# Two score units in one step, Exp after the transpose, gains in the turned copy, a second token buffer, and one 512-column residual add

## The chip, the cores and the metric

The kernel runs on 8 cores of one Trainium2 chip, each on its own eighth of the batch, without exchange between cores. The metric is the device time of the slowest core in microseconds; the kernel before takes 385.81 us (median of 3 runs, 385.75 to 386.07).

## The reference, cut to what matters

Three transformer layers and one cross-attention layer, all in fp32. Per core 8 sequences of 128 tokens and 256 features.

```python
y = transformer_layer(1, ctx, ctx, ctx, True, P(0))       # layer 0, with feed-forward
x = transformer_layer(1, x, x, x, False, P(1))            # layer 1, without
x = transformer_layer(0, x, x, y, True, P(2))             # layer 2, keys from x, values from y
x = cross_attention(x, ctx)                               # 16 heads of 16, then a layer norm

def attention(q, k, v, ...):                              # 8 heads of 32; q and k share a weight
    scores = q @ k.T / sqrt(dk)
    sc = softmax(where(damb, scores, NEG)) * smb * damb
    dist = sqrt(clip((sum(sc) - cumsum(sc)) * |i - j|, 0))
    te = clip(exp(-softplus(gammas) * dist), 1e-5, 1e5)
    scores = where(smb & damb, scores * te, NEG)
    return softmax(scores) @ v                            # in layer 2 the first query gives zero

x = layernorm(query + concat @ oW.T + ob, ln1_g, ln1_b)
x = layernorm(x + relu(x @ w1.T + b1) @ w2.T + b2, ln2_g, ln2_b)     # layers 0 and 2
```

So each layer has two softmaxes per head, and a layer norm behind every output projection and feed-forward. The gumbel mask, the distances and the padding mask are prepared at the start.

## The kernel before, in words

A core's eight sequences are four groups of two (G = 2). For each group and layer the heads are split in two units: in the layers, a unit is four heads of both sequences; in the cross layer, it is eight of the sixteen heads of one sequence. A unit of a layer goes through these steps, each of them a function of the same name:

- scores (L841 on): four bias matmuls in bf16 (L859) and sixteen fp32 matmuls of 32 x 64 places (L873) write a `scores_ps` buffer of 128 x 1024. There are two such buffers, and units take them in turn. In the cross layer the bias is L863 and the four score matmuls are L883, with keys that `diag_blocks` (L675) has laid out in blocks with zeros.
- max1 (VectorE, L1224), exp1 (ScalarE, L1085, eight Exp, each with a sum over keys that is read by a second instruction), dist and x (VectorE, a scan L1233 and eight scaled products L1246), ln, root, effect (ScalarE, L1115 to L1125), scores2 (VectorE, L1259), which frees the score buffer, select (GpSimd, L1398), max2 (VectorE, L1267).
- exp2 (ScalarE, L1085 again: eight Exp on `X` in place, with sums), recip (VectorE, L1273), widen (GpSimd, L1415: the reciprocals spread to 128 columns), pt (TensorE transposes, L897; read from PSUM into `probs_f` by VectorE or ScalarE, L615), att (TensorE: two transposes of the widened reciprocals L915, then values, L919 and L926), spread (ScalarE copies the turned reciprocals, L1137) and a product on VectorE (L620).

A cross unit has scores, max1, exp1 (whose Exp goes straight from the score buffer to `XX` and is the softmax), recip, widen, pt (L901), att (L931, L936), spread.

Behind them: o (output projection, L947, with a bias row L822), sums (VectorE: residual add in two halves L1298, statistics L1305 and L1308, scaling by the gain L1311), dev (GpSimd: 1/sqrt), tok (VectorE, L1325: times that, plus the norm's bias), turn (TensorE transposes L955, copied by L622), then up (L827), half and down (L997), or the next layer's k, v, q. Projections to features are L827, to tokens L835.

An fp32 matmul stands as two records in the trace; a transpose and a bf16 matmul as one. `warm` steps (L1005) are matmuls on zeros.

The order on each engine is a table written by hand or by a planner (TENSOR_PLAN, SCALAR_PLAN, VECTOR_PLAN, POOL_PLAN); an entry like `2.scores.1.0` is group, step, layer and unit. Each engine runs its table strictly in order and waits on semaphores. TensorE's general results go to four PSUM banks by the table BANKS.

Of the kernel before, what the change touches and what calls it, by code (L numbers as in the profile page):

```python
# [57 lines left out]
V_COLS, K_COLS, UP_COLS = 2 * C, L * C, 2 * FC  # L58

NORMS = 6  # L60
ROWS = 7
O_ROWS, V2_ROW, DOWN_ROWS = (0, 1, 3, 6), 2, {0: 4, 2: 5}
# [3 lines left out]
UNIT_KINDS = ("scores", "diag", "max1", "exp1", "dist", "x", "ln", "root", "effect", "scores2", "select", "max2", "exp2",  # L66
# [5 lines left out]
TOKEN_SLOTS = {(0, 1): 1, (1, 1): 2, (2, 2): 2, (0, 2): 2}  # L72
# [15 lines left out]
    0.k.0 0.warm.1.7 0.scores.0.1 0.scores.0.0 0.v.1 0.v.0 0.k.1 1.k.0 1.warm.1.3 0.vx 0.kx 0.scores.1.0 0.fold  # L88
    2.warm.1.4 0.scores.1.1 0.pt.0.1.0 0.pt.0.1.1 3.warm.0.13 0.pt.0.0.0 4.warm.0.3 0.pt.0.0.1 1.k.1 0.att.0.1
    0.att.0.0 1.v.0 1.scores.0.0 0.o.0 1.scores.0.1 0.pt.1.0.0 0.pt.1.0.1 6.warm.2.8 0.turn.0.1 7.warm.3.5 0.up.0.2  # L90
    0.pt.1.1.0 0.up.0.1 0.pt.1.1.1 0.up.0.0 0.att.1.0 0.up.0.3 0.att.1.1 1.scores.1.0 0.o.1 1.v.1 1.scores.1.1
    1.pt.0.0.0 0.half.0 0.turn.1.1 1.pt.0.0.1 0.down.0 1.pt.0.1.0 1.pt.0.1.1 0.k.2 1.att.0.1 1.att.0.0 1.kx
    0.scores.2.0 2.k.1 1.o.0 0.scores.2.1 1.pt.1.0.0 2.k.0 0.turn.0.2 1.pt.1.1.0 1.pt.1.0.1 0.v.2 1.turn.0.1 1.att.1.0
    1.pt.1.1.1 1.up.0.1 1.up.0.3 1.att.1.1 2.scores.1.1 1.up.0.2 1.up.0.0 0.pt.2.0.0 2.scores.1.0 0.pt.2.0.1 1.half.0
    0.pt.2.1.0 0.pt.2.1.1 2.v.0 0.att.2.0 0.att.2.1 2.v.1 0.o.2 1.down.0 1.o.1 2.scores.0.0 2.pt.1.1.0 0.turn.2.1
    2.pt.1.1.1 2.scores.0.1 0.up.2.0 0.up.2.1 0.up.2.2 0.up.2.3 0.half.2 2.pt.1.0.0 2.pt.1.0.1 0.down.2 1.turn.1.1
    3.k.1 1.turn.0.2 1.k.2 0.turn.2.2 2.att.1.1 0.q 2.att.1.0 0.scores.3.1.0 0.scores.3.1.1 2.pt.0.0.0 2.pt.0.1.0
    2.pt.0.0.1 2.o.1 2.pt.0.1.1 2.att.0.0 0.pt.3.1.0.0 0.pt.3.1.0.1 0.scores.3.0.0 2.att.0.1 0.pt.3.1.1.0 0.pt.3.1.1.1
    0.scores.3.0.1 2.o.0 0.att.3.1.0 1.scores.2.1 0.pt.3.0.0.0 0.att.3.1.1 0.pt.3.0.0.1 1.scores.2.0 2.turn.0.1
    2.turn.1.1 0.pt.3.0.1.0 1.v.2 2.up.0.2 2.up.0.1 0.pt.3.0.1.1 2.k.2 2.up.0.3 0.att.3.0.0 0.att.3.0.1 2.scores.2.0  # L100
    2.up.0.0 1.pt.2.1.0 3.scores.1.1 1.pt.2.1.1 2.half.0 2.down.0 1.pt.2.0.0 1.pt.2.0.1 1.att.2.1 1.vx 3.v.1 1.att.2.0
    2.scores.2.1 1.o.2 3.k.0 2.turn.0.2 3.scores.1.0 3.v.0 2.pt.2.0.0 1.turn.2.1 2.v.2 2.pt.2.0.1 3.pt.1.1.0 1.up.2.1
    1.up.2.0 3.pt.1.1.1 1.up.2.2 1.up.2.3 2.att.2.0 3.scores.0.1 1.half.2 2.pt.2.1.0 2.pt.2.1.1 1.down.2 3.scores.0.0
    2.att.2.1 3.att.1.1 3.pt.1.0.0 3.pt.1.0.1 2.o.2 1.turn.2.2 3.att.1.0 1.q 0.o.3 2.turn.2.1 3.o.1 2.up.2.0 2.up.2.3
    2.up.2.1 2.up.2.2 2.half.2 2.down.2 3.pt.0.1.0 3.turn.1.1 1.scores.3.0.1 3.pt.0.0.0 3.pt.0.0.1 3.pt.0.1.1 3.k.2
    1.scores.3.0.0 3.att.0.0 3.att.0.1 3.scores.2.0 3.o.0 1.pt.3.0.1.0 1.pt.3.0.1.1 2.kx 3.scores.2.1 2.turn.2.2
    3.turn.0.1 1.pt.3.0.0.0 1.pt.3.0.0.1 3.up.0.0 3.up.0.2 3.up.0.1 3.up.0.3 3.half.0 3.down.0 1.att.3.0.0
    1.scores.3.1.0 1.scores.3.1.1 1.att.3.0.1 3.pt.2.1.0 3.turn.0.2 2.q 3.v.2 3.pt.2.1.1 3.pt.2.0.0 3.pt.2.0.1
    2.scores.3.1.1 3.att.2.1 3.att.2.0 1.pt.3.1.0.0 1.pt.3.1.1.0 1.pt.3.1.1.1 1.pt.3.1.0.1 3.o.2 1.att.3.1.0
    2.scores.3.1.0 1.att.3.1.1 2.scores.3.0.0 2.pt.3.1.1.0 3.turn.2.1 2.pt.3.1.1.1 1.o.3 3.up.2.0 3.up.2.2 3.up.2.1  # L110
    3.up.2.3 3.half.2 3.down.2 2.pt.3.1.0.0 2.pt.3.1.0.1 2.vx 2.scores.3.0.1 2.att.3.1.1 3.turn.2.2 3.kx 3.q
# [167 lines left out]
def of_cross(g, step):  # L279
    return not is_layer(step[1])  # L280
# [54 lines left out]
def check_reuse():  # L335
# [16 lines left out]
    for i in range(2):  # L352
        rule(lambda step: [("scores", u) for u in units[step[1]]], "k", chosen=lambda g, step: step[1] % 2 == i)
# [1146 lines left out]
```

## Time and profile before

| what | before |
|---|---|
| time, median of 3 | 385.81 us |
| the profiled execution's own time | 386.0 us |
| its span, slowest core | 384.3 us |
| TensorE, VectorE, ScalarE, GpSimd busy | 364.1, 341.9, 310.6, 107.5 us |
| chain that ended last, by engine | PE 48%, DVE 37%, ACT 7%, issue 4% |

Spans of the cores lie between 380.9 and 384.3 us, with a mean granted TensorE clock of 0.984 to 0.989. Busy time is the union of an engine's records; a record of TensorE ends later than the next one can start, so the time that a step of TensorE takes is read from one start to the next. The rows are shown further down.

### The profile page before, as it was taken

To read this page: it belongs to the slowest core of one execution; us is meant where nothing else is said; L and a number is where in the kernel's file an instruction comes from. 1 tells how busy PE (TensorE), PEld (TensorE's weight loads), DVE (VectorE), ACT (ScalarE), POOL (GpSimd) and SP (SyncE) were. 2 spreads that over 40 slices of the span, in tenths; PEclk is the share of its full clock that TensorE was granted. 3 is DMA by queue.
4 is the path that set the end of the run, shared out by engine and by line. 5 is a ranking of instruction groups with operands and counts; after the bars stand their busy time and mean duration, and the time that the engine had idled before them with its cause. 6 is when DMAs were issued, how large, how long until landed. Compare 5 with 4: busy or idle time off the path is not lost.

```text
span 384.3 us, 10051 instructions; the slowest of 8 cores (380.9 to 384.3 us)
## 1 busy us (share of the span) xinstructions
PE 364.1 (95%) x3544; PEld 276.8 (72%) x3544; DVE 341.9 (89%) x888; ACT 310.6 (81%) x1269; POOL 107.5 (28%) x236
## 2 busy tenths in 40 slices
PE   8599799999999999999999999999999999999992
PEld 4476476787778778866778788788778866787561
DVE  3789989999999999999999999899999888717883
ACT  4179989899999969889999999967878798274780
POOL 4003031323422061343211352330623242103421
PEclk9799989999999999999999999999999999999999
DMA  2899961040000100000000200000000000000001
GB/s 69 180 230 204 333 214 37 3 96 3 2 3 3 53 17 29 1 3 2 3 2 3 84 1 2 2 4 2 0 29 3 0 2 2 2 1 2 1 29 55
DMA packets 7756, 16.36 MB, mean 43 GB/s; under 512 B 3138, under 2 KB 3710, under 8 KB 6940
## 3 DMA queue, kind: packets, MB, share of 16 engines
q1 hardware_dynamic: 7004, 15.10, 13.8%
q10 hardware_dynamic: 704, 0.64, 0.8%
q8 instruction: 28, 0.46, 0.5%
q14 instruction: 20, 0.16, 0.1%
HBM read 14.66 MB, written 1.07 MB: 41 GB/s over the span
## 4 chain that ended last, share of the span: by engine, by line
PE 48%; DVE 37%; ACT 7%; issue 4%; DMA 1%; POOL 1%; SPq 0%; DVEq 0%; POOLq 0%; ACTq 0%
PE gen_ps L827 12%; DVE X L1246 7%; PE gen_ps L997 6%; PE gen_ps L947 5%; DVE E L1233 4%; PE gen_ps L835 4%; PE gen_ps L901 3%; PE scores_ps L883 3%; ACT X L1085 3%; DVE tok L1325 3%; DVE X L1259 3%; PE scores_ps L873 3%; DVE nm L1224 2%; DVE res L1298 2%; ACT E L1085 2%
## 5 line engine op out<-in xcount | busy, mean ns | idle before, releaser
L1085 ACT ACTIVATE X<-X,nm 128x128 f32<-128x128 f32 x192 | 69.2, 371 | 7.9 <-DVE nm L1268 7.7
L1085 ACT ACTIVATE E<-scores_ps,nm 128x128 f32<-128x128 f32 x192 | 67.3, 377 | 9.2 <-DVE nm L1224 9.0
L1398 POOL TENSOR_TENSOR X<-X,later_keys 128x256 f32<-128x256 f32 x48 | 35.3, 757 | 106.0 <-DVE X L1259 106.0
L827 PE MATMUL gen_ps<-f_buf,up_w 128*128 128x256 f32 x256 | 58.5, 382 | 0.2 <-DVE f_buf L622 0.2
L997 PE MATMUL gen_ps<-down_w,hidden 128*128 128x256 f32 x256 | 57.9, 380 | 0.0
L1224 DVE TENSOR_REDUCE nm<-scores_ps 128x8 f32<-128x1024 f32 x40 | 48.4, 1213 | 5.5 <-PE scores_ps L873 3.9
L827 PEld LDWEIGHTS gen_ps<-f_buf,up_w 128*128 128x128 f32 x256 | 47.4, 190 | 7.9 <-issue 1.1
L997 PEld LDWEIGHTS gen_ps<-down_w,hidden 128*128 128x128 f32 x256 | 47.7, 190 | 6.9 <-DVE hidden L652 0.2
L1246 DVE SCALAR_TENSOR_TENSOR X<-E,rz,pos_f 128x128 f32<-128x128 f32 x192 | 47.2, 315 | 0.7
L1085 ACT ACTIVATE XX<-scores_ps,nm 128x128 f32<-128x128 f32 x128 | 45.1, 393 | 3.1 <-DVE nm L1224 2.1
L1085 ACT ACTIVATION_READ_ACCUMULATOR E<-scores_ps,nm 128x1 f32 x192 | 41.7, 217 | 0.0
L1233 DVE TENSOR_TENSOR_SCAN E<-chain,E 128x768 f32<-128x768 bf16 x24 | 40.9, 1704 | 0.0
L1085 ACT ACTIVATION_READ_ACCUMULATOR X<-X,nm 128x1 f32 x192 | 37.8, 197 | 0.0
L1415 POOL TENSOR_SCALAR rz_wide<-rz 128x128 f32<-128x128 f32 x40 | 13.7, 356 | 68.0 <-DVE rz L1273 64.8
L1085 ACT ACTIVATION_READ_ACCUMULATOR XX<-scores_ps,nm 128x1 f32 x128 | 29.7, 232 | 0.0
L873 PE MATMUL scores_ps<-k_f 32*64 32x128 f32 x768 | 28.2, 286 | 0.7 <-DVE k_f L634 0.7
L1115 ACT ACTIVATE X<-X,root_floor 128x768 f32<-128x768 f32 x24 | 22.9, 954 | 5.6 <-DVE X L1246 5.4
L873 PEld LDWEIGHTS scores_ps<-k_f 32*64 32x64 f32 x768 | 22.1, 139 | 6.4 <-issue 5.4
L615 ACT COPY probs_f<-gen_ps 128x384 f32<-128x384 f32 (+1 forms) x41 | 21.1, 529 | 5.5 <-PE gen_ps L901 3.5
L947 PE MATMUL gen_ps<-small_w,att_f 128*128 128x256 f32 x96 | 24.6, 386 | 0.9 <-issue 0.7
L1259 DVE SCALAR_TENSOR_TENSOR X<-X,scores_ps 128x512 f32<-128x512 f32 (+1 forms) x48 | 24.2, 546 | 0.9 <-ACT X L1125 0.9
L615 DVE COPY probs_f<-gen_ps 128x384 f32<-128x384 f32 (+1 forms) x39 | 23.4, 605 | 0.8 <-PE gen_ps L901 0.3
(141 smaller groups left out, 759.4 us busy)
## 6 DMA issues: line engine op xcount, KB each, us to landing
up_w<-in_up SPq DMA_DIRECT2D x2, 1024.0 KB, 11.1
down_w<-in_down SPq DMA_DIRECT2D x2, 1024.0 KB, 13.2
small_w<-in_small_w SPq DMA_DIRECT2D x3, 512.0 KB, 10.6
norms<-in_norms SPq DMA_DIRECT2D x1, 1536.0 KB, 12.0
small_w<-in_small_w SPq DMA_DIRECT2D x1, 1280.0 KB, 8.1
ctx_f<-in_ctx_f SPq DMA_DIRECT2D x4, 256.0 KB, 3.4
x_f<-in_x_f SPq DMA_DIRECT2D x4, 256.0 KB, 3.5
ctx_t<-in_ctx_t SPq DMA_DIRECT2D x4, 256.0 KB, 5.7
```

The lines of the kernel that those rows point to most:

```text
L615: last = copy(probs_f[:, P_SLOT[g, u], half * n:(half + 1) * n], ps[:, 0:n])
L827: mm = nc.tensor.matmul(ps[:, i * T:(i + 1) * T], w[:, k, c * P:(c + 1) * P], src[:, k, :], start=(k == 0), stop=(k == C - 1))
L873: mm = nc.tensor.matmul(out[halves[b], bank * BANK + at:bank * BANK + at + S], k[head, c, first:first + HALF], k[head, c, b * S:(b + 1) * ...
L947: nc.tensor.matmul(out, att[:, c, b, :], w[:, c, :], start=(c == 0), stop=False)
L997: nc.tensor.matmul(out, hidden[:, f, b * S:(b + 1) * S], down_w[l][:, f, :], start=(f == 0), stop=False)
L1085: a = nc.scalar.activation(dst[:, to:to + n], src[:, at:at + n], ACT.Exp, bias=minus_max[:, h:h + 1], accum_out=sums[:, h:h + 1])
L1115: nc.scalar.activation(x, x, ACT.Ln, bias=root_floor[:, :]).then_inc(ln_done, 1)
L1224: nc.vector.tensor_reduce(nm1[:, UNIT[g, u], :], unit_heads(scores_ps[SLOT[g, u]][:, :]), AX_X, ALU.max, negate=True).then_inc(max1_done, 1)
L1233: nc.vector.tensor_tensor_scan(e, chain[FIRST_KEY_MASK[l]][:, ::-1], e, 0.0, ALU.mult, ALU.add).then_inc(scan_done, 1)
L1246: ins = nc.vector.scalar_tensor_tensor(out=X[:, p, first:first + n], in0=E[:, E_SLOT[g, u], first + 1:first + n + 1], scalar=rz1[:, UNIT[g ...
L1259: ins = nc.vector.scalar_tensor_tensor(out=part, in0=part, scalar=1e-5, in1=scored[:, :, early, 0:HALF if early else S], op0=ALU.max, op1= ...
L1398: ins = nc.gpsimd.tensor_tensor(part, part, later, ALU.add)
```

## The change

Each edit, in the words of the code:

- **Scores.** One step writes both units of a layer (both `scores_ps` buffers), or both units of one sequence in the cross layer: eight bias matmuls, then 32 matmuls with the two units interleaved, or, in the cross layer, sixteen 32 x 64 matmuls of 256 columns instead of eight 64 x 64 ones of 512. The step waits until both buffers are free. The key blocks of `diag_blocks` hold two copies instead of four.
- **Second softmax.** `exp2`, `recip` and `widen` go. VectorE subtracts the maxima (`sub`, and `xsub` for the cross layer, from PSUM), TensorE turns the differences, and ScalarE's read of the turned tile is the Exp; VectorE reads none of these any more. The sums come from matmuls of the turned exponentials with ones (`z_ones`, `pair_ones`), the reciprocal from Ln and Exp on ScalarE in `spread`. In layer 2 the first query's column is set to zero there.
- **Norms.** Inside the network, tok only subtracts the mean and multiplies by 1/sqrt (on VectorE, or on ScalarE with a shift from GpSimd). The gain and bias are applied per feature when `turn` is read, and GpSimd multiplies the token buffer by the gain (`gain`) for the residual; the norm's bias is folded into the row that the next projection adds anyway (`rows`, with the small loads `norm_rows`). The last norm stays as it was, but for the add.
- **Residual.** One add of 512 columns in place of two of 256; `res` has three places, the token buffer of layers 0 and 2 two.
- The tables are written anew; early values (`dup`) go mostly to ScalarE.

```diff
 def scores(g, u):
-    p = SLOT[g, u]
-    wait(pe, scores_free[p], bank_order[p].before(g, ("scores", u)))
+    for p in range(2):
+        wait(pe, scores_free[p], scores_order.before(g, ("scores", u)))
...
+                for b in range(2):
+                    for p in range(2):
+                        for bank in range(2):
...
+                    for c in range(C):
+                        for half in range(2):
+                            for quarter in range(4):
+                                rows_ = slice(quarter * 32, (quarter + 1) * 32)
+                                at = (quarter % 2) * BANK + c * 2 * S
...
+                                mm = nc.tensor.matmul(scores_ps[quarter // 2][halves[half], at:at + 2 * S],
+                                                      q_f[rows_, Q_SLOT[g], c, queries], xk_diag[rows_, DIAG_SLOT[g, u + (c,)], :],
 def read(eng, vector, g, step):          # pt
-    last = copy(probs_f[:, P_SLOT[g, u], half * n:(half + 1) * n], ps[:, 0:n])
+    last = nc.scalar.activation(dst, ps[:, 0:n], ACT.Exp)
 def read(eng, vector, g, step):          # turn
-    last = copy(turned(g, *step[1:]).rearrange("p c n -> p (c n)"), ps[:, :])
+    for c in range(C):
+        if vector: last = nc.vector.tensor_scalar(dst, src, gain, bias, ALU.mult, ALU.add)
+        else: last = nc.scalar.activation(dst, src, ACT.Identity, bias=bias, scale=gain)
+def minus_max(eng, ops, table, g, u):
+    for early, (part, n) in enumerate(((late_part(x), S), (early_part(x), HALF))):
+        ins = ops.tensor_tensor(part, part, heads[:, early].unsqueeze(2).to_broadcast([P, 4, n]), ALU.add)
+def minus_max_cross(g, u):
+    for i, done in enumerate((probs_half, scores_free[slot])):
+        nc.vector.tensor_tensor(unit_heads(XX[..., part]), unit_heads(scores_ps[slot][:, part]), heads, ALU.add).then_inc(done, 1)
 def attend(ps, g, u):
-    for early in range(2):
-        nc.tensor.transpose(spread_to[:, 1 - early], wide[:, early * P:(early + 1) * P], ident[:, :])
+    for b in range(G):
+        for early in range(2):
+            for j in range(4):
+                nc.tensor.matmul(ps[j * DK:(j + 1) * DK, ...], column, probs[:, first:first + HALF], start=True, stop=True)
 def spread(g, u):
-    nc.scalar.copy(dst, ps[:, n:2 * n]).then_inc(spread_done, 1)
+    nc.scalar.activation(dst, ps[:, n:2 * n], ACT.Ln).then_inc(z_logs, 1)
+    act.wait_ge(z_logs, spread_order.upto(g, ("spread", u)))
+    nc.scalar.activation(dst, dst, ACT.Exp, scale=-1.0).then_inc(spread_done, 1)
 def norm_sums(g, l, which):
+    dve.wait_ge(gain_done, ...)
+    nc.vector.tensor_tensor(res[:, i].rearrange("p b d -> p (b d)"), ps[:, :], residual(g, l, which)..., ALU.add)
...
+    if l < L:
+        return
 def norm_tokens(g, l, which):
+    if l < L:
+        ins = nc.vector.tensor_scalar(norm_out(g, l, which)[:, b, :], res[:, i, b, :], moments[:, i, b, 0:1],
+                                      rstd[:, i, b:b + 1], ALU.subtract, ALU.mult)
+def act_tokens(g, l, which):
+    act.wait_ge(shift_done, shift_order.upto(g, ("dev", l, which)))
+    a = nc.scalar.activation(norm_out(g, l, which)[:, b, :], res[:, i, b, :], ACT.Identity, bias=shift[:, i, b:b + 1], scale=rstd[:, i, b:b + 1])
+def gain(g, l, which):                   # GpSimd
+    nc.gpsimd.tensor_tensor(tokens, tokens, norm_g[:, norm_row(l, which), :].unsqueeze(1).to_broadcast([P, G, D]), ALU.mult)
-TOKEN_SLOTS = {(0, 1): 1, (1, 1): 2, (2, 2): 2, (0, 2): 2}
+TOKEN_SLOTS = {(0, 1): 2, (1, 1): 2, (2, 2): 2, (0, 2): 2}
```

Where instructions moved. TensorE, at the first scores of group 2 (layer 1), before: the bias, the scores, part of the feed-forward, a transpose of group 0's `X`, and the second unit's scores.

```order
L859 MATMUL scores_ps<-dam_bias,turned_bf 64x512 x4
L873 MATMUL scores_ps<-k_f 64x128 x16
L827 MATMUL gen_ps<-f_buf,up_w 128x256 x8
L897 MATMUL gen_ps<-ident,X 128x128 x3
L859 MATMUL scores_ps<-dam_bias,turned_bf 64x512 x4
L873 MATMUL scores_ps<-k_f 64x128 x16
```

The feed-forward stood between the two units' scores. After, at the same scores:

```order
L872 MATMUL gen_ps<-f_buf,up_w 128x256 x16
L970 MATMUL gen_ps<-probs_f,z_ones 32x64 x16
L975 MATMUL gen_ps<-probs_f,v_t 32x64 x8
L982 MATMUL gen_ps<-probs_f,v_low 32x64 x8
L905 MATMUL scores_ps<-dam_bias,turned_bf 64x512 x8
L921 MATMUL scores_ps<-k_f 64x128 x32
L950 MATMUL gen_ps<-ident,X 128x128 x6
```

The whole feed-forward and an attention step, now with sixteen matmuls against ones, stand ahead of one scores step of both units, and both of group 0's transposes behind it.

TensorE near the program's end, the cross layer of group 3, before (L835 makes the values, L947 with L822 is group 2's output projection):

```order
L901 MATMUL gen_ps<-ident,XX 128x128 x4
L835 MATMUL gen_ps<-small_w,ctx_f 128x256 x4
L863 MATMUL scores_ps<-pad_bias,ones 64x512 x4
L883 MATMUL scores_ps<-xk_diag,q_f 64x512 x4
L901 MATMUL gen_ps<-ident,XX 128x128 x4
L947 MATMUL gen_ps<-small_w,xatt_f 128x256 x2
L822 MATMUL gen_ps<-row_bias,ones 128x256
```

The last unit's scores are followed by another unit's transposes and the projection. After (L990 and L996 are the attention):

```order
L1007 MATMUL gen_ps<-small_w,xatt_f 128x256 x2
L867 MATMUL gen_ps<-row_bias,ones 128x256
L909 MATMUL scores_ps<-pad_bias,ones 64x512 x8
L936 MATMUL scores_ps<-xk_diag,q_f 64x256 x16
L954 MATMUL gen_ps<-ident,XX 128x128 x16
L990 MATMUL gen_ps<-probs_f,pair_ones 32x128 x8
L996 MATMUL gen_ps<-probs_f,xv_t 32x128 x8
```

The projection now stands ahead of the last scores step, and sixteen transposes of the other sequence behind it.

ScalarE, at the cross layers of groups 1 and 2 beside layer 2 of group 3, before (L615 reads turned tiles, L1137 spreads):

```order
L1085 ACTIVATE XX,z<-scores_ps,nm 128x128 x8
L615 COPY probs_f<-gen_ps 128x384
L1085 ACTIVATE XX,z<-scores_ps,nm 128x128 x8
L1137 COPY att_f<-gen_ps 128x256 x2
L615 COPY probs_f<-gen_ps 128x512
```

Each cross unit held ScalarE for eight Exp with their sums. After, with L642 the read with Exp, L1194 and L1197 the Ln and the Exp of a reciprocal, L1186 the tokens, L656 the turned copy with gain and bias:

```order
L642 ACTIVATE probs_f<-gen_ps 128x512
L1194 ACTIVATE xatt_f<-gen_ps 128x128
L1197 ACTIVATE xatt_f<-xatt_f 128x128
L1186 ACTIVATE tok<-res,shift,rstd 128x256 x2
L656 ACTIVATE f_buf<-gen_ps,cols 128x256 x2
```

The rows of eight are gone; the read of 512 columns is the Exp, and tokens and turned copies with a gain stand on ScalarE.

## Rows read from the trace of the kernel before

**Rows 1.** The page, part 1: busy us, share of the span, instructions.

```profile
span 384.3 us, 10051 instructions; the slowest of 8 cores (380.9 to 384.3 us)
PE 364.1 (95%) x3544; PEld 276.8 (72%) x3544; DVE 341.9 (89%) x888; ACT 310.6 (81%) x1269; POOL 107.5 (28%) x236
```

**Rows 2.** Busy by stretch: us; PE, PEld, DVE, ACT, POOL; clock; DMA share, GB/s.

```profile
0.00:62.10 62.10, 53.29 (x452) 34.44 (x453) 50.20 (x133) 45.29 (x177) 13.68 (x42) 0.92 0.71 196
62.10:120.00 57.90, 55.63 (x601) 44.00 (x601) 57.80 (x152) 54.82 (x210) 17.22 (x34) 1.00 0.07 18
300.00:360.00 60.00, 59.79 (x509) 44.41 (x512) 43.33 (x111) 37.70 (x167) 15.63 (x37) 1.00 0.01 1
```

**Rows 3.** Timeline of TensorE, a layer unit's scores: start us, us, instruction.

```profile
94.22 0.41 PE L859 MATMUL scores_ps<-dam_bias,turned_bf 64*64 64x512 bf16 x4
94.56 1.10 PE L873 MATMUL scores_ps<-k_f 32*64 32x128 f32 x32
95.59 0.48 PE L827 MATMUL gen_ps<-x_f,small_w 128*128 128x256 f32 x1
```

**Rows 4.** Timeline of TensorE, a cross unit's scores.

```profile
362.31 0.41 PE L863 MATMUL scores_ps<-pad_bias,ones 64*64 64x512 bf16 x4
362.56 1.03 PE L883 MATMUL scores_ps<-xk_diag,q_f 64*64 64x512 f32 x8
363.51 0.66 PE L901 MATMUL gen_ps<-ident,XX 128*128 128x128 f32 x4
```

**Rows 5.** Timeline of TensorE, a layer unit's attention.

```profile
90.44 0.38 PE L915 MATMUL gen_ps<-ident,rz_wide 128*128 128x128 f32 x2
90.75 0.43 PE L919 MATMUL gen_ps<-probs_f,v_t 128*32 128x64 f32 x16
91.00 0.41 PE L926 MATMUL gen_ps<-probs_f,v_low 128*32 128x64 f32 x16
91.34 0.33 PE L915 MATMUL gen_ps<-ident,rz_wide 128*128 128x128 f32 x1
```

**Rows 6.** Timeline of TensorE, a cross unit's attention.

```profile
369.47 0.27 PE L931 MATMUL gen_ps<-ident,rz_wide 128*128 128x128 f32 x1
369.68 0.65 PE L936 MATMUL gen_ps<-probs_f,xv_t 128*32 128x128 f32 x16
370.25 0.33 PE L901 MATMUL gen_ps<-ident,XX 128*128 128x128 f32 x1
```

**Rows 7.** Groups of VectorE: busy us, mean ns | idle before; the second keeps forms apart.

```profile
L615 DVE COPY probs_f<-gen_ps 128x384 f32<-128x384 f32 (+1 forms) x39 | 23.4, 605 | 0.8 <-PE gen_ps L901 0.3 <-PE gen_ps L897 0.2
L615 DVE COPY probs_f<-gen_ps 128x512 f32<-128x512 f32 x18 | 12.0, 678 | 0.5 <-PE gen_ps L901 0.3
L1311 DVE SCALAR_TENSOR_TENSOR res<-res,moments,norms 128x256 f32<-128x256 f32 x48 | 20.8, 475 | 0.0
L1325 DVE SCALAR_TENSOR_TENSOR tok<-res,rstd,norms 128x256 f32<-128x256 f32 x40 | 19.0, 519 | 1.3 <-POOL rstd L1427 1.3
L1259 DVE SCALAR_TENSOR_TENSOR X<-X,scores_ps 128x512 f32<-128x512 f32 (+1 forms) x48 | 24.2, 546 | 0.9 <-ACT X L1125 0.9
```

**Rows 8.** Chain that ended last, 116 to 123 us: second and first exponentials.

```profile
116.92 0.92 ACT X L1085 x5
...
117.95 1.95 ACT X L1085 x11
119.90 2.77 ACT E L1085 x16
```

**Rows 9.** Timeline, 70 to 72 us: a score buffer freed and refilled.

```profile
70.19 1.00 DVE L1259 SCALAR_TENSOR_TENSOR X<-X,scores_ps 128x512 f32<-128x512 f32 x2
...
71.86 0.41 PE L859 MATMUL scores_ps<-dam_bias,turned_bf 64*64 64x512 bf16 x4
```

**Rows 10.** Stretch 5.2 to 62.1 us, the matmuls on zeros (L1005) alone.

```profile
5.20:62.10 56.90, 10.73 (x44) 4.15 (x43) 0.91 0.74 203
```

**Rows 11.** Chain that ended last, near the end: the last spread.

```profile
374.76 0.28 ACT xatt_f L1137
```

More of the change, by code:

```diff
@@ L605, in read @@
                 wait_loaded(eng, g, "pad_mask")
-            if kind in ("k", "up") and once(("cols", vector)):
+            if kind in ("k", "up", "turn") and once(("cols", vector)):
                 eng.wait_ge(dve_ready, 1)
@@ L621, in read @@
             elif kind == "turn":
-                last = copy(turned(g, *step[1:]).rearrange("p c n -> p (c n)"), ps[:, :])
+                n = norm_row(*step[1:])
+                for c in range(C):
+                    src, dst = ps[:, c * T:(c + 1) * T], turned(g, *step[1:])[:, c, :]
+                    gain, bias = (norm_cols[:, i, n, c:c + 1] for i in range(2))
+                    if vector:
+                        last = nc.vector.tensor_scalar(dst, src, gain, bias, ALU.mult, ALU.add)
+                    else:
+                        last = nc.scalar.activation(dst, src, ACT.Identity, bias=bias, scale=gain)
             elif kind == "q":
@@ L671, in diag_blocks @@
             if last is not None:
-                eng.wait_ge(scores_done, scores_order.upto(last[0], ("scores", last[1][1])))
+                eng.wait_ge(scores_done, scores_order.upto(last[0], both(last[1][1])))
             read_out(eng, g, ("kx",))
-            for j in range(4):
+            for j in range(2):
                 ins = ops.tensor_scalar(xk_diag[:, slot, j * S:(j + 1) * S], xk_f[:, XK_SLOT[g], u[2], b * S:(b + 1) * S],
@@ L864, in scores @@
[L864 to L866 removed]
+                for p in range(2):
+                    for bank, place in quarters:
+                        rows_ = halves[bank]
+                        dst = scores_ps[p][halves[place], bank * BANK:(bank + 1) * BANK]
+                        if l < L:
+                            nc.tensor.matmul(dst, turned_bf[rows_, rows_], dam_window(l, rows_, p), start=True, stop=False)
+                        else:
+                            first = g * T + u[1] * S
+                            bias = pad_bias[rows_, first:first + S].unsqueeze(1).to_broadcast([HALF, BANK // S, S])
+                            nc.tensor.matmul(dst, ones3[rows_, 0:HALF], bias, start=True, stop=False)
@@ L1281, in fold @@
                 read_out(dve, g, ("fold",))
+                link(nc.vector.tensor_tensor(rows[:, :], rows[:, :], norm_rows, ALU.add))
                 split(rows[:, :], rows_parts, rows_ready)
             def norm_sums(g, l, which):
-                if once("norms"):
+                if l == L and once("norms"):
                     dve.wait_ge(norms_in, 16)
@@ L1370, in _ @@
             nc.gpsimd.memset(half_shift[HALF:P, 1:2], float(-HALF))
-            for first in (0, HALF):
-                link(nc.gpsimd.memset(keep_row[first:first + 1, :], 0.0))
+            for half in range(2):
+                nc.gpsimd.memset(z_ones[half * HALF:(half + 1) * HALF, 1 + half, :], 1.0)
             for first in (0, HALF):
```

611 lines of the change are left out of this document (318 added, 293 removed).

## The prediction

> **What bounds the kernel now.** I read the page's first part first: TensorE is busy for 364.1 us of 384.3, VectorE for 341.9, ScalarE for 310.6 [rows 1]. A busy TensorE proves little, since its records overlap, so I took the stretches next. From 300 to 360 us TensorE shows 59.79 us busy of 60 while VectorE has 43.33 and ScalarE 37.70: there it binds alone. From 62.1 to 120 us VectorE has 57.80 of 57.90 and TensorE 55.63, 2.3 us short: both bind. Before 62.1 us TensorE lacks 8.8 us, at a mean clock of 0.92 [rows 2], and 10.7 us of its time are matmuls on zeros that do no work of the kernel [rows 10]. So the end is set by TensorE's own work, but for the first 62 us, which the chain of the first layers sets. What follows is therefore TensorE's time, from one step's first start to the next step's first start. Matmuls in fp32 stand twice in the trace, once in the order.
>
> **The scores step, layers.** A unit's step begins at 94.22, its sixteen matmuls at 94.56, the next step at 95.59: 0.34 + 1.03 = 1.37 us [rows 3], two units 2.74. The joint step issues eight bias matmuls and 32 of the same shape. The bias ones stand on four places, so a second turn comes on top; a 512-column bf16 matmul is 10.73/44 = 0.24 us in the padding row [rows 10]: 0.34 + 0.24 = 0.58. The 32 stand on eight places of the array (four groups of 32 rows, two of 64 columns) instead of four. If eight run at once, they take the 1.03 us of sixteen on four; I add 0.03 for more starts. If they don't, 2.06. Only four at once are shown in this trace, so both ends stay. I take 1.06, since sixteen matmuls on four places were four at once all along: the step is 1.64, and twelve of them save 12 x 1.10 = 13.2 us (lower end 12 x 0.10 = 1.2).
>
> **The scores step, cross layer.** 362.31, 362.56, 363.51: 0.25 + 0.95 = 1.20 us [rows 4], two units 2.40. Jointly: eight bias matmuls, 0.49; sixteen matmuls of half the columns on twice the places, 0.95 again if eight run at once, 1.90 if not. The key matmuls now have another tile shape than the bias ones; that change is the 0.09 by which the bias rows of layer and cross differ (0.34 against 0.25 in rows 3 and 4). 1.53 us, eight times: 8 x 0.87 = 7.0 us saved (lower end 8 x 0.08 = 0.6 lost).
>
> **The attention step.** Two transposes of the widened reciprocals go: 90.44 to 90.75, 0.31 us. Sixteen 64-column matmuls against ones come; eight of that shape take 0.25 us (90.75 to 91.00) [rows 5], so 0.50, at most 0.68 where each eight took as long as those that follow. 24 x 0.19 = 4.6 us more (0 to 8.9). In the cross layer one transpose of 0.21 us goes and eight matmuls of the shape that takes 0.57 come [rows 6]; the 0.57 holds a change of shape, so 0.50: 16 x 0.29 = 4.6 us more (0 to 5.8). Two more zero matmuls: 0.5. Projections, feed-forward and transposes keep their number.
> TensorE in sum: -13.2 - 7.0 + 4.6 + 4.6 + 0.5 = -10.5 us.
>
> A rule of the Trainium skill speaks against these terms: its page "TensorE: Matmul & The Clock Gate", section "Wait — 56ns, not 53.3ns?", has the starts of two matmuls never closer than about 25 ns, however small they are. Here sixteen records fill 0.25 us [rows 5], which is 16 ns each, so the trace already goes below it; what it would make of the sum stands under the rivals.
>
> **ScalarE** loses the second exponentials, 0.92 + 1.95 = 2.87 us for a unit's sixteen records, and the cross ones, by the layer row about 2.77 [rows 8]: 24 x 2.87 + 16 x 2.77 = 113 us. It gains all 80 reads of turned tiles (39 more by about 0.55, VectorE's 0.678 [rows 7] being the bound above: 21 to 26), 40 second passes for the reciprocal (by the 0.28 us of a 128-column read [rows 11] and somewhat more for 256: 14), 13 token steps, eleven copies of early values and more reads of keys and hidden values (some 35 by rows of 0.3 to 0.5 us). About -40 us; it has slack before and after.
>
> **VectorE** loses 39 reads (23.4), 40 of 48 scalings (17.3 of 20.8), 26 of 40 token instructions (12.4 of 19.0) [rows 7], eleven copies of early values and the reciprocals (about 16). It gains 32 subtractions from PSUM of 512 columns (0.678 as the read of that size: 21.7) and 24 pairs in SBUF (2 x 0.546: 26.2) [rows 7]. About -21 us, a few more with the keys and hidden values that go to ScalarE. From 342 it comes to some 315 in a span of 370: no longer level with TensorE.
>
> **GpSimd** drops the widening, half of the key blocks and gets 16 gains and 13 shifts; a third busy either way. The residual sum now waits on VectorE for that gain, with the maxima of the next unit queued behind it; but the gain runs right after the turn, and before its sum come the whole feed-forward or the next layer, so it is long done. The added small loads on SP pass only the later masks. ScalarE's token steps wait for GpSimd's small operations, with exponentials queued behind; VectorE paid that wait before. I cost these at nothing; cover gone, they fall under the first rival.
>
> **Start and end.** In the first 62 us there are 19.5 us (8.8 + 10.7) without work, set by the chain through VectorE and ScalarE. Per unit that chain loses 2.87 us of exponentials, a reciprocal, a widening and two transposes, and gets 1.1 us of subtraction and a read with Exp; against that a joint step gives no unit before both. Between 0 and 10 I take 4 us. Of the 2.3 us that TensorE lacks from 62 to 120 us, and the little later, I take 1.5. At the end the last unit's reciprocal is a second pass on ScalarE, 0.28 and a handover [rows 11]: +0.6.
>
> **Sum.** 384.3 - 10.5 - 4 - 1.5 + 0.6 = 368.9 us of span; the profiled execution took 386.0, 1.7 more, so 370.6; it lies 0.2 over the median of 385.81: 370.4 us.
>
> **Rivals.**
> 1. The joint step waits. Slower. It needs both score buffers free. Today the buffer is freed at 70.19 + 1.00 = 71.19 and refilled at 71.86 [rows 9], 0.7 us later: the refill already follows closely, and the other buffer falls free some 4 us apart. Where the order has no other work for TensorE, each of the 20 steps waits, and both engines behind it run dry. From 15.4/20 = 0.77 us a step the gain is gone; at 1.5 us, a third of that distance, it is 30 us and the time 400. Against it: two units alternate on VectorE and ScalarE within a joint step, these lose 20 to 40 us each, and feed-forward and projections of other groups can be put there. Chance 0.12, of which 0.03 lands near zero.
> 2. Eight matmuls don't run at once. Layers -1.2, cross +0.6, attention +9.2, zeros +0.5, start and rest as before: +4.2, 390.0 us. For it: no row shows more than four. Against: eight records follow each other on a place in 1.03 us [rows 3], 0.13 each, and four in 0.57 [rows 6], 0.14 each, of 128 columns both: the length of the stream costs, not the number of starts. 0.05.
> 3. A floor between starts of 0.025 us a record, where rows show 0.016: the 64 records of a layer step take 1.6 us, saving 12 x 0.56 = 6.7; cross 7.0; the ones cost 24 x 0.49 = 11.8 and 4.6; +3.2 with the zeros, and 384.1 us in all. That is the skill's 25 ns floor named above. 0.03.
> 4. TensorE alone binds from early on: the first 62 us give 10, and all 3.4 us of later idle time go: 385.8 - 10.5 - 10 - 3.4 + 0.6 = 362.5 us. For it: VectorE's 99.8% from 62 to 120 us is relieved by some 8%. Against: the chain of a unit is long whatever its engines' load. 0.20.
>
> **Numbers.** The forecast (364 to 377 us by its terms) 0.60, the rivals 0.12, 0.05, 0.03 and 0.20. The range that holds eight in ten: 359 to 382 us, from a little below rival 4 to just under rival 3; rivals 1 and 2 are left out. The likeliest case alone is 364 to 377. A measurement tells a difference of 0.2% (0.8 us). Faster: 0.60 + 0.20 + 0.03 + a little of rival 1's near end, 0.84; within 0.2%: 0.03; slower: 0.08 + 0.05 = 0.13.
>
> **What would show it.** In the changed profile a layer's joint step takes about 1.64 us from its first bias matmul to the next step's start, a cross one 1.53; at 2.6 and 2.5 rival 2 holds. The matmuls with ones take 0.5 us a unit; at 0.8, rival 3. TensorE's idle time before the bias matmuls stays under 5 us in all; at 15 or more, rival 1. VectorE is busy for 300 to 320 us, ScalarE for 260 to 280. The first feed-forward matmul comes between 55 and 62 us. I am wrong if TensorE's share falls under 90% in the stretch from 62 us on, for then its work is no longer what sets the end.

## The result and the profile after

The changed kernel takes 392.3 and 391.9 us against 385.8: 1.0165 of the time before, 95% interval 1.0140 to 1.0189, so it is slower by 1.6%. Measured again beside e11 and e12 it was 1.0169 (1.0149 to 1.0190). I had forecast 370.4 us. Executions in which a die's cores were granted a lower clock throughout are left out; where few of a kernel's others remain, the spans of its cores on undisturbed dies are given.

First the page's part 1 of the changed kernel, then its stretches, as in [rows 1, 2]; the last stretch is everything from 62.1 us on.

```profile
span 390.5 us, 11536 instructions; the slowest of 8 cores (384.3 to 390.5 us)
PE 354.7 (91%) x4634; PEld 280.8 (72%) x4634; DVE 328.1 (84%) x754; ACT 269.0 (69%) x799; POOL 112.8 (29%) x197
```

```profile
0.00:62.10 62.10, 51.83 (x588) 33.95 (x588) 50.87 (x126) 43.05 (x143) 15.21 (x46) 0.95 0.57 147
62.10:120.00 57.90, 49.88 (x594) 41.48 (x595) 49.80 (x122) 47.43 (x133) 21.05 (x29) 0.88 0.16 58
300.00:360.00 60.00, 59.44 (x690) 48.47 (x689) 41.53 (x92) 27.16 (x62) 15.06 (x29) 1.00 0.02 6
62.10:390.50 328.40, 302.92 (x4046) 246.90 (x4046) 277.27 (x629) 225.99 (x656) 97.61 (x152) 0.97 0.06 20
```

From 62.1 to 120 us TensorE, short of 2.3 us before, is now short of 8.0, and its mean granted clock falls to 0.88. VectorE and ScalarE fall too (57.80 to 49.80, 54.82 to 47.43): no engine is full there, which points to a chain of waits.

TensorE's own work did get shorter. The joint steps and the attention, from TensorE's timeline, answer to [rows 3 to 5]; a start less the start before it is the time of a step.

```profile
121.40 0.65 PE L970 MATMUL gen_ps<-probs_f,z_ones 128*32 128x64 f32 x32
121.87 0.41 PE L975 MATMUL gen_ps<-probs_f,v_t 128*32 128x64 f32 x16
122.09 0.41 PE L982 MATMUL gen_ps<-probs_f,v_low 128*32 128x64 f32 x16
122.43 0.63 PE L905 MATMUL scores_ps<-dam_bias,turned_bf 64*64 64x512 bf16 x8
122.99 1.21 PE L921 MATMUL scores_ps<-k_f 32*64 32x128 f32 x64
124.12 0.87 PE L950 MATMUL gen_ps<-ident,X 128*128 128x128 f32 x6
...
171.82 0.63 PE L909 MATMUL scores_ps<-pad_bias,ones 64*64 64x512 bf16 x8
172.38 1.12 PE L936 MATMUL scores_ps<-xk_diag,q_f 32*64 32x256 f32 x32
173.43 1.20 PE L950 MATMUL gen_ps<-ident,X 128*128 128x128 f32 x9
```

A layer's joint step takes 124.12 - 122.43 = 1.69 us, a cross one 1.61, the ones 0.47 a unit. I sorted TensorE's time, from its first matmul of work (at 5.27, 6.19 and 6.68 us) to its last, by step: the usual time of each kind of step (its lower quartile in that kernel) counts as work, all beyond it (idling, the lower clock, zeros) as loss. The last column is the kernel of e12 below, in which the cause is mended.

| us | before | changed | mended |
|---|---|---|---|
| work | 333.4 | 318.1 | 318.0 |
| loss to 60 us | 23.2 | 23.8 | 23.6 |
| loss 60 to 120 | 6.5 | 14.7 | 6.9 |
| loss 120 to 300 | 6.2 | 13.9 | 8.6 |
| loss from 300 | 2.9 | 6.8 | 4.7 |

So 15.3 us of work went and 20.4 us of loss came; 0.9 us more is the later start of the first work. The waits of TensorE in the changed kernel (total us, times, longest) say behind what:

```profile
PE gen_ps L1015 <- ACT tok L1186: 12.0, 6, 4.0
PE scores_ps L905 <- DMA dam_bias<-dam_rows: 3.7, 1, 3.7
PE gen_ps L950 <- DVE X L704: 2.9, 5, 1.2
PE scores_ps L905 <- issue: 2.9, 1, 2.9
PE gen_ps L1007 <- DVE xatt_f L647: 2.3, 1, 2.3
...
PE scores_ps L905 <- DVE X L1339: 1.1, 2, 0.7
```

Joint steps wait for a score buffer for 4.0 us in all. The view names VectorE's L1339, which frees it, for 1.1 us; the 2.9 us put down to "issue" are such a wait too, since they end as VectorE frees the second buffer at 30.58 + 1.02 = 31.60:

```profile
30.58 1.02 DVE L1339 SCALAR_TENSOR_TENSOR X<-X,scores_ps 128x512 f32<-128x512 f32 x2 [0.96 <-ACT X L1176]
...
31.70 0.63 PE L905 MATMUL scores_ps<-dam_bias,turned_bf 64*64 64x512 bf16 x8 [2.88 <-issue]
```

The turn of the tokens waits 12.0 us for ScalarE's tok. The first of its two long waits, on all engines:

```profile
59.55 0.30 DVE L1382 BATCH_NORM_AGGREGATE moments<-stats 128x2 f32<-128x6 f32 x2
59.76 1.00 DVE L704 TENSOR_TENSOR X<-X,nm 128x512 f32<-128x512 f32 x2
...
60.55 0.78 POOL L1495 TENSOR_TENSOR rstd<-rstd,neg_half 128x2 f32<-128x2 f32 x1
...
60.78 1.71 DVE L1302 TENSOR_TENSOR_SCAN E<-chain,E 128x768 f32<-128x768 bf16 x1
61.43 2.97 POOL L1499 TENSOR_SCALAR shift<-moments,rstd 128x1 f32<-128x1 f32 x2
62.58 1.71 DVE L1302 TENSOR_TENSOR_SCAN E<-chain,E 128x768 f32<-128x768 bf16 x1
64.44 1.09 ACT L1186 ACTIVATE tok<-res,shift,rstd 128x256 f32<-128x256 f32 x2 [3.45 <-POOL shift L1499]
65.67 1.09 PE L1015 MATMUL gen_ps<-ident,tok 128*128 128x128 f32 x4 [3.90 <-ACT tok L1186]
...
78.05 0.50 POOL L1499 TENSOR_SCALAR shift<-moments,rstd 128x1 f32<-128x1 f32 x2
```

Two shifts of one column last 2.97 us, until the second scan ends; at 78.05, where VectorE runs a reduction, two last 0.50. Of the 26 shifts eight were longer than usual, by 7.2 us in sum; seven of them stand beside a scan or a subtraction of VectorE, which read two operands in SBUF. Behind such a wait TensorE also runs slower; the stretch of the idling, and the one behind it:

```profile
61.80:65.60 3.80, 0.00 (x0) 0.00 (x0) 3.80 (x11) 1.16 (x3) 2.60 (x2) 0.74 0.84 276
65.60:69.60 4.00, 3.93 (x71) 3.28 (x72) 1.00 (x4) 3.26 (x9) 0.00 (x0) 0.50 0.96 375
```

After 3.8 us without work the granted clock is 0.50, the 1.2 GHz level. It works the other way round too: GpSimd's gain holds VectorE.

```profile
97.52 1.41 POOL L1486 TENSOR_TENSOR X<-X,later_keys 128x256 f32<-128x256 f32 x2
98.31 2.58 DVE L704 TENSOR_TENSOR X<-X,nm 128x512 f32<-128x512 f32 x2
98.89 1.72 POOL L1510 TENSOR_TENSOR tok<-tok,norms 128x512 f32<-128x512 f32 x1
...
262.60 1.39 POOL L1510 TENSOR_TENSOR tok<-tok,norms 128x512 f32<-128x512 f32 x1 [0.25 <-PE gen_ps L1015]
262.79 1.74 DVE L1399 TENSOR_SCALAR tok<-res,moments,rstd 128x256 f32<-128x256 f32 x2
...
378.23 1.26 POOL L1510 TENSOR_TENSOR tok<-tok,norms 128x512 f32<-128x512 f32 x1
378.29 1.87 DVE L1406 SCALAR_TENSOR_TENSOR out_t<-res,rstd,norms 128x256 f32<-128x256 f32 x2
...
380.47 1.44 PE L1007 MATMUL gen_ps<-small_w,xatt_f 128*128 128x256 f32 x4 [2.28 <-DVE xatt_f L647]
```

Two subtractions that take 1.00 us at 59.76 take 2.58 here: the first starts beside a select (L1486) that was there before the change and is 0.5 us longer than usual, the second starts beside the gain and is 1.1 us longer. Over the kernel, nine instructions of VectorE that start beside a gain take 8.7 us more in sum than the median of their kind and shape, each at most 1.1 us more. (Counted with five that meet a select first and a gain after, it is 14 instructions and 10.6 us.)

This is what the Trainium skill states in "SBUF — State Buffer", section "Who interferes with whom": an instruction of VectorE with two inputs in SBUF, or in a mode that takes both ports, and one of GpSimd that reads SBUF exclude each other for a whole instruction. The rows agree: a shift beside a scan lasts until 0.1 us after the scan's end, and one beside a reduction its usual 0.25 us.

### The profile page after: what moved, and what is told of

The parts are those of the page before. It is cut to its first block and busy times, and to the rows that moved or that the text cites. A ratio compares the mean times of both kernels' runs of the same rounds, so it can differ in the third digit from the quotient of the medians.

```text
span 390.5 us, 11536 instructions; the slowest of 8 cores (384.3 to 390.5 us)
## 1 busy us (share of the span) xinstructions
PE 354.7 (91%) x4634; PEld 280.8 (72%) x4634; DVE 328.1 (84%) x754; ACT 269.0 (69%) x799; POOL 112.8 (29%) x197
## 5 line engine op out<-in xcount | busy, mean ns | idle before, releaser
L1486 POOL TENSOR_TENSOR X<-X,later_keys 128x256 f32<-128x256 f32 x48 | 35.1, 753 | 118.3 <-DVE X L1339 118.3
L642 ACT ACTIVATE probs_f<-gen_ps 128x384 f32<-128x384 f32 (+1 forms) x80 | 40.5, 539 | 31.4 <-PE gen_ps L954 18.1
L1493 POOL TENSOR_TENSOR rstd<-moments,eps_col 128x2 f32<-128x2 f32 x24 | 6.9, 288 | 141.5 <-DVE moments L1382 141.5
L1145 ACT ACTIVATION_READ_ACCUMULATOR E<-scores_ps,nm 128x1 f32 x192 | 44.8, 233 | 0.0
L704 DVE TENSOR_TENSOR X<-X,nm 128x512 f32<-128x512 f32 (+1 forms) x48 | 33.4, 736 | 0.3
L1339 DVE SCALAR_TENSOR_TENSOR X<-X,scores_ps 128x512 f32<-128x512 f32 (+1 forms) x48 | 24.1, 545 | 4.4 <-ACT X L1176 4.4
L688 ACT ACTIVATE hidden<-gen_ps,cols 128x256 f32<-128x256 f32 x48 | 19.5, 471 | 11.7 <-PE gen_ps L872 11.7
L1186 ACT ACTIVATE tok<-res,shift,rstd 128x256 f32<-128x256 f32 x26 | 14.2, 592 | 18.2 <-POOL shift L1499 18.2
L950 PE MATMUL gen_ps<-ident,X 128*128 128x128 f32 x144 | 23.0, 290 | 2.9 <-DVE X L704 2.9
L1015 PE MATMUL gen_ps<-ident,tok 128*128 128x128 f32 x80 | 13.2, 291 | 13.3 <-ACT tok L1186 12.0
L1510 POOL TENSOR_TENSOR tok<-tok,norms 128x512 f32<-128x512 f32 x16 | 22.8, 1429 | 7.1 <-PE gen_ps L1015 7.1
L950 PEld LDWEIGHTS gen_ps<-ident,X 128*128 128x128 f32 x144 | 17.1, 147 | 8.8 <-issue 6.8
```

The costliest lines, as they stand in the source:

```text
L642: last = nc.scalar.activation(dst, ps[:, 0:n], ACT.Exp)
L704: ins = ops.tensor_tensor(part, part, heads[:, early].unsqueeze(2).to_broadcast([P, 4, n]), ALU.add)
L950: mm = nc.tensor.transpose(ps[:, i * S:(i + 1) * S], X[:, X_SLOT[g, u], first:first + S], ident[:, :])
L1145: a = nc.scalar.activation(dst[:, to:to + S], src[:, at:at + S], ACT.Exp, bias=minus_max[:, h:h + 1], accum_out=sums[:, h:h + 1])
L1339: ins = nc.vector.scalar_tensor_tensor(out=part, in0=part, scalar=1e-5, in1=scored[:, :, early, 0:HALF if early else S], op0=ALU.max, op1= ...
L1486: ins = nc.gpsimd.tensor_tensor(part, part, later, ALU.add)
```

## Experiments

Theory A: the loss comes from these meetings of GpSimd and VectorE (at first I thought of the shifts only, late and with them tokens, turn and clock; the gains came in with e6). Theory B: the joint step hands VectorE and ScalarE two units in a lump, and something would be late whatever GpSimd does.

**e1, shift on ScalarE.**

```diff
-                        ins = nc.gpsimd.tensor_scalar(shift[...], moments[...], rstd[...], -1.0, ALU.mult, ALU.mult)
+                nc.scalar.activation(shift[:, i, :], moments[:, i, :, 0], ACT.Identity, scale=-1.0)
+                    nc.scalar.activation(shift[:, i, b:b + 1], shift[:, i, b:b + 1], ACT.Identity, scale=rstd[...])
```

> The thirteen shifts (minus mean times 1/sqrt) go from GpSimd to three small instructions on ScalarE. Theory A (the token steps on ScalarE wait for GpSimd's shifts, which last 1.0 to 1.8 us instead of 0.26 while VectorE scans or subtracts in SBUF): TensorE's wait for tokens before its transposes falls from 12.0 us to 5 or less, the half-speed stretches behind the two long waits shrink, and the time falls from 392 to 380 to 385 us. Theory B (the joint step hands VectorE and ScalarE two units in a lump, so the tokens are late whatever the shift costs): the wait moves to another releaser, TensorE idles within 2 us as long, and the time stays at 390 to 393.

385.3 us in the one comparable run; 24 undisturbed cores have a mean of 380.2 us where the changed kernel's 16 have 387.6. TensorE's wait for tokens falls to 4.6 us; the same place as above, a little earlier:

```profile
60.67 1.71 DVE L1312 TENSOR_TENSOR_SCAN E<-chain,E 128x768 f32<-128x768 bf16 x1
61.25 0.48 ACT L1189 ACTIVATE shift<-shift,rstd 128x1 f32<-128x1 f32 x2 [0.28 <-POOL rstd L1505]
61.76 1.09 ACT L1196 ACTIVATE tok<-res,shift,rstd 128x256 f32<-128x256 f32 x2
63.00 0.63 PE L1017 MATMUL gen_ps<-ident,tok 128*128 128x128 f32 x4 [1.33 <-ACT tok L1196]
```

The scan doesn't hold ScalarE; the four transposes are back at 0.63 us. The time is at the upper edge of theory A's range, far from theory B's 390 to 393, and some 7 us of the loss are explained.

**e5, scan after shift.**

```diff
             def sum_of_later(g, u):
+                if (g, u) in SCAN_AFTER:      # two of 24 scans
+                    dve.wait_ge(shift_done, ...)
```

> The shifts stay on GpSimd, but at the two places where TensorE waits 3.9 us for tokens the scan on VectorE (two operands in SBUF, 1.71 us) starts only when the two shifts are done. If the scan is what keeps the shifts (one starting beside it ends with it, others last 0.26 us), both shifts take about 0.5 us instead of 3.0 and 2.5, VectorE loses 0.7 us at each place, TensorE's longest waits for tokens fall from 3.9 to about 1.5 us, and the time falls by 4 to 7 us to 385 to 388. If the shifts are slow by themselves there, VectorE waits 2.5 to 3 us more and the time is 392 or above.

386.9 us (one comparable run; 20 undisturbed cores 383.6). With the shifts still on GpSimd:

```profile
60.94 0.50 POOL L1503 TENSOR_SCALAR shift<-moments,rstd 128x1 f32<-128x1 f32 x2
61.59 1.71 DVE L1306 TENSOR_TENSOR_SCAN E<-chain,E 128x768 f32<-128x768 bf16 x1
62.71 0.63 PE L1016 MATMUL gen_ps<-ident,tok 128*128 128x128 f32 x4 [1.43 <-ACT tok L1187]
```

Two shifts take 0.50 us once the scan waits for them: it was the scan that kept them.

**e2, tokens on VectorE.** Thirteen `tok` entries move from SCALAR_PLAN to VECTOR_PLAN, one entry behind their sums.

> All thirteen token steps of ScalarE go to VectorE, one entry behind their sums, as all of them stood before the change; no shift is left on GpSimd. Theory A: TensorE's wait for tokens falls to 3 us or less and the time to 378 to 386 us, less than in the run with the shift on ScalarE only where VectorE's 13.7 us more hold up maxima and scans. Theory B: VectorE gets 13.7 us more work in an already full stretch (to 150 us), so the time stays at 390 or rises to 396.

1.0296 (1.0262 to 1.0330): a miss, slower than the changed kernel. The wait for tokens does fall, to 2.5 us, but VectorE (338.5 us busy) is late with the subtractions, for which TensorE had waited 2.9 us:

```profile
PE gen_ps L950 <- DVE X L704: 7.4, 7, 2.1
```

With e1, where ScalarE makes the same tokens and the time falls, this says that the shift was the fault and not that ScalarE makes the tokens; VectorE has no room for them.

**e3, zeros ahead of two turns.** `7.warm.b.13` goes ahead of `0.turn.0.1` and `1.turn.0.1` in TENSOR_PLAN.

> Thirteen matmuls on zeros (about 2.9 us) stand ahead of each of the two transposes of tokens that wait 3.9 us; nothing else is changed, so the wait stays and only TensorE's idling goes. If the clock that falls to its lower level in that idling costs what the rows say (the items behind it take 2.6 and 2.8 us longer than the same ones at the higher level), the time falls by 4 to 6 us to 386 to 388. If those items are followed by slack anyway, it stays at 391 to 392.

1.0082 (1.0060 to 1.0103), 388.8 us: 3.5 us less than the changed kernel, a little under what I expected. In 65.4 to 69.4 us the granted clock, the last figure but two, is now 1.00:

```profile
65.40:69.40 4.00, 3.83 (x78) 3.28 (x79) 1.77 (x7) 3.88 (x9) 0.00 (x0) 1.00 0.97 384
```

Of the 7 us that e1 takes off, about half can thus be had without shortening the wait, by keeping the clock up behind it.

**e4, units in turn.**

```diff
-                    for c in range(C):
+                    for p, c in [(p, c) for p in range(2) for c in range(C)]:
```

> In the layers' joint scores step the second unit's sixteen matmuls follow the first unit's instead of alternating with them, so that they stand on four places of the array at a time; waits and order of steps stay. If eight at once is what shortens the step, it takes 2.6 us instead of 1.69, that is 12 x 0.9 = 11 us more of TensorE. Where TensorE's work sets the end (my prediction's bound) the time rises by 9 to 12 us to 401 to 404; where its waits set it (theory A and B both for the first 150 us, half of the steps) by 3 to 7.

The step takes 2.10 us, not 2.6: by the order of the records the second unit's matmuls start 0.51 us after the first's, beside those still to come, so the edit kept the units only half apart. That is 12 x 0.41 = 4.9 us of work, and the time rises by 5.0 us (397.1 against 392.1). TensorE's work counted in full even in this kernel; the waits don't swallow it.

**e6, gain of one column.** GpSimd multiplies `tokens[:, :, 0]` alone.

> GpSimd multiplies one column of the tokens by the gain instead of 256, so that the residual uses tokens without gain; 16 x 1.3 = 20 us of GpSimd go. If GpSimd's gains hold up VectorE's subtractions in SBUF as the scans hold up the shifts, the mean of a subtraction falls from 736 to about 550 ns, VectorE loses some 9 us of busy time, and the time falls by 1 to 5 us, most of it in the first 280 us, where VectorE is full. If the subtraction is slow for another reason (its operand repeated over columns), its mean stays above 700 ns and the time within 1 us of 392.

On 16 undisturbed cores the mean is 380.3 us, 7.4 less than the changed kernel: more than I expected. Subtractions in the changed kernel, then on such a core:

```profile
L704 DVE TENSOR_TENSOR X<-X,nm 128x512 f32<-128x512 f32 (+1 forms) x48 | 33.4, 736 | 0.3
L704 DVE TENSOR_TENSOR X<-X,nm 128x512 f32<-128x512 f32 (+1 forms) x48 | 28.6, 636 | 0.3
```

The mean falls from 736 to 636 ns, not to 550: eleven of them start beside selects on GpSimd, which were there before, and are longer by 4.2 us in sum. So theory A had been too narrow: the gains cost as much as the shifts.

**e7, all mended.** The shift of e1, some zeros ahead of turns and the last projection, the last gain ahead of the last but one norm on GpSimd.

> The shift on ScalarE as in the first experiment, four and seven matmuls on zeros ahead of the two transposes of tokens that then wait 1.3 and 1.8 us, and at the end group 3's last gain ahead of group 2's last norm on GpSimd, the last product on VectorE ahead of group 2's last tokens, and nine matmuls on zeros ahead of the last projection. From 385.3 us for the shift alone: the end gets 1.2 us from the product that no longer waits for tokens stretched from 0.87 to 1.87 us, and 0.9 us from the projection at the higher clock; the other zeros 1 to 2 us. Theory A expects 381 to 384 us, faster than both kernels. If what is left is VectorE's load (theory B's lump), only the end moves and it is 383 to 385.

0.9947 (0.9934 to 0.9960), 383.2 us: 0.5% faster than before, in the range where both theories met, so it decides nothing.

**e8 and e9, gain in four, and e7 without gain.**

```diff
+                for half in range(4):
+                    part = slice(half * D // 4, (half + 1) * D // 4)
+                    ins = nc.gpsimd.tensor_tensor(tokens[:, :, part], tokens[:, :, part], ...[part]..., ALU.mult)
```

> The mended kernel of the run before (383.2 us), with each gain on GpSimd done in four instructions of 64 columns of both sequences instead of one of 256. In the changed kernel the gains lengthened 13 instructions of VectorE by 9.7 us in sum, each by up to 1.2 us, as long as the gain had still to run. If the two engines take their operands by turns, a whole instruction at a time, an instruction of VectorE then waits for a quarter of a gain only: the 9.7 us fall to 3 to 5, and the time falls by 1 to 4 us to 379 to 382. If GpSimd takes VectorE's share over the whole gain however it is cut, or the four starts cost more than they free, the sum stays at 9 to 12 us and the time at 383 or above.

> The mended kernel with one column of the gain instead of 256 (the residual uses tokens without gain): what the change would take if neither the shifts nor the gains met VectorE. If the two are what my forecast left out, the time comes near it: the shift was worth 7.4 us and the gain 7.4 us on the cores that ran undisturbed, so from 392 to 375 to 378 us with the end mended. If VectorE's and ScalarE's other new work holds the kernel there anyway, it stays at 380 to 383.

On this chip the kernel before took 391.4 us (median), so only ratios speak: 0.9717 (0.9674 to 0.9761) and 0.9707 (0.9664 to 0.9750). As an estimate, if the ratios carry over, that is 375 of the 385.8 us on the other chips, e8 below and e9 at the lower end of what I expected. What the gains add to VectorE's instructions, counted as above, is 8.3 us in e7, 4.0 in four pieces, 0.1 without. The two ratios can't be told apart, so cut in four the gain costs no more than the measurement can see. GpSimd takes longer over it (below), which nobody waits for.

**e10 to e12, on one chip.** The changed kernel again; with the gain in four; with the gain in four and the shift on ScalarE, no zeros.

> The changed kernel as it is, beside the next two on the same chip, since chips differ (the kernel before took 385.3 us in one call and 391.4 in the last). Both theories: 1.014 to 1.019 of the time before.

> The changed kernel with nothing but each gain cut into four instructions; the shifts stay on GpSimd. If the gains hold up VectorE by their length, the 9.7 us by which they lengthen its instructions fall to about 5 and the time falls by 2 to 5 us against the changed kernel of this call; the two waits of 3.9 us for tokens stay. If cutting is worth something only once the shifts are gone, less than 1 us.

> The changed kernel with the shift on ScalarE and the gain in four, and nothing else: no zeros, the end as it was. If these two places are where the forecast gain went (theory A), the time falls by 8 to 12 us against the changed kernel of this call, that is below the kernel before by 0.5 to 1.5%; the rest of the mended kernel (zeros, order at the end) is then worth about 2 us. If the joint step's lump is what costs (theory B), it stays within 4 us of the changed kernel.

392.4 us, 386.4 to 387.0 us (1.0026, interval 1.0014 to 1.0038), and 377.0 and 378.1 us. The gain alone is worth 5.5 us, both 15, more than I expected. Theory B's limit of 4 us is passed. A subtraction beside a gain in the last kernel:

```profile
93.86 2.42 POOL L1516 TENSOR_TENSOR tok<-tok,norms 128x128 f32<-128x128 f32 x4
93.86 1.28 DVE L706 TENSOR_TENSOR X<-X,nm 128x512 f32<-128x512 f32 x2
```

Two subtractions take 1.28 us, where they take 1.00 undisturbed and took 2.58 beside a select and a whole gain, and the gain takes 2.42 instead of 1.72.

**e13 and e14, the first output earlier, and e12 again.** SCALAR_PLAN, VECTOR_PLAN and TENSOR_PLAN put `0.spread.0.*`, `0.att.0.*` with `0.sums.0.1`, and `0.o.0` earlier.

> On the kernel with the shift on ScalarE and the gain in four: the two reciprocals of the first attention go ahead of ScalarE's copies of early values and of values, their products and the first residual sum go ahead of maxima and subtractions on VectorE, and the first output projection goes ahead of two transposes on TensorE. My forecast had the first feed-forward matmul at 55 to 62 us; it came at 68.6 us in the changed kernel and at 65.2 without the two waits on GpSimd, against 62.1 before, though the first attention ends 1.2 us earlier than before. If the written order holds the first tokens back there, the first feed-forward matmul comes at 61 to 64 us and the time falls by 1 to 3 us against the kernel without these moves in this call. If the chain is as long whatever the order, or the second half of the heads gets late instead, the matmul moves by less than 1 us and the time by less than 1 us.

> The kernel with the shift on ScalarE and the gain in four as it was, beside the run with the earlier first output on the same chip; in its first call only two of its executions can be compared. 0.975 to 0.985 of the time before.

e14: 0.9791 (0.9774 to 0.9807), 377.4 to 377.9 us, faster than both kernels. e13: 0.9910 (0.9898 to 0.9923), 4.8 us slower than e14, a miss: the projection comes 1.85 us earlier, but TensorE then waits 3.4 us for the tokens, and the first feed-forward matmul comes at 68.5 us instead of 65.1.

```profile
66.17 0.63 PE L1017 MATMUL gen_ps<-ident,tok 128*128 128x128 f32 x4 [3.41 <-ACT tok L1196]
```

These moves don't shorten the chain of the first layers; whether another order would is open.

## Why the prediction was wrong

- **TensorE's work: right, somewhat small.** Joint steps 1.69 and 1.61 us (said 1.64 and 1.53), ones 0.47 a unit (0.50). Scores steps cost 18.9 us less (said 20.2), attention 4.4 more (said 9.2), output projections 1.2 less. In all -15.3 us where I had -10.5. Rivals 2 and 3 are out: eight small matmuls do run at once, and 64 records start in 1.13 us.
- **Rival 1, the joint step waits: out as the main cause.** 4.0 us for score buffers in 20 steps, 0.2 us a step where the gain would have gone at 0.77. But with the load at the start (3.7 us, 4.1 before) TensorE idles 7.7 us before bias matmuls, over the 5 that I had named and under the 15.
- **The step that failed: GpSimd.** "ScalarE's token steps wait for GpSimd's small operations ...; VectorE paid that wait before. I cost these at nothing; cover gone, they fall under the first rival." So I saw the place and priced it at nothing in the forecast; what came was this wait for GpSimd, not the rival's wait for score buffers. VectorE had waited 1.3 us for 1/sqrt in the whole kernel [rows 7]; the change put two more instructions behind it on the same engine, which VectorE's scans keep for 2.5 to 3 us where it counts. I had counted their work, not where they stand nor whom they meet. In e1 and e5 moving or releasing them gave 7.4 and 4.0 us. Of the later idle time I took off 1.5 us; the loss from 60 us on rose by 19.8.
- **The gains, costed at nothing because their result comes in time.** It does come in time, 2.4 us or more ahead of the sum that reads it; what costs is that some of VectorE's instructions can't run beside it. This is also part of why VectorE has 328 us and not 300 to 320: a subtraction was priced at 0.546 us [rows 7] and took 0.736, some 0.10 of it by gains and 0.09 by selects.
- **Start, -4 us: missed.** Loss to 60 us is 0.6 higher. The first feed-forward matmul came at 68.6 us, at 65.1 with shift and gain mended, against 55 to 62 said and 62.1 before. The two waits are part of it. The joint step's wait of 2.9 us at 31.70 lies there too, and 2.6 us of it stay with the cause mended; what it costs, and the rest, stayed open.
- **End, +0.6: too small.** From the last sequence's first ScalarE read to the last matmul it takes 383.62 - 378.25 = 5.4 us, before 377.48 - 374.76 = 2.7. The last product waits for group 2's tokens, stretched to 1.87 us by a gain (378.29 above), and the last projection runs behind 2.28 us of idling.
- **My own sign of being wrong** did not show: TensorE's share from 62.1 us on is 302.92 / 328.40 = 92%, above the 90% I had set, while its loss had more than doubled. The limit was too loose: half-speed records count as busy (3.93 of 4.00 us at 65.60).

With shift and gain mended, the kernel takes 377.6 us: the forecast's mechanism holds for TensorE's saving, and its range (359 to 382) holds this kernel, not the one that was written. That is partly luck. It is still 7 us above the forecast: TensorE's work fell by 4.8 us more than I said, while the 5.5 us that I took off the start and the later idle time didn't come, the loss is 5.0 us above that of before, and the first work starts 1.4 us later.

## What to carry to other kernels

When work moves to GpSimd, look in the trace at what VectorE runs in the same microseconds: small instructions in a chain are the worst placed beside long ones of VectorE with two SBUF operands, and long ones beside a full VectorE should be cut: both were worth 15 of 392 us here. A result that is "long done" when it is needed can still cost, if its making excludes another engine. And price a wait of TensorE with the slower stretch behind it.

## What the runs showed of the hardware

- A GpSimd instruction of 128x1 lasts 0.25 us beside a reduction and up to 1.82 us beside a scan. A gain of 128x512 adds up to 1.1 us to an instruction of VectorE, also to one with a single large SBUF operand (0.9 us at 262.79 above); in four pieces it adds at most 0.3 us to one.
- 64 fp32 records of 32 x 64 places start in 1.13 us, 18 ns each, on eight places of the array.
- In the changed kernel the granted clock was 0.50 behind 3.8 us of idling; in e3, where matmuls on zeros had filled most of it (2.99 us), it was 1.00 at the same place.
